# Order of score steps, weighted sums and next-batch pieces in a pair of attention units

### What is the reference?

```python
q, k, v = proj(hs, Wq, bq), proj(at, Wk, bk), proj(at, Wv, bv)   # heads of 16
scores = jnp.clip(jnp.einsum('bhsd,bhtd->bhst', q, k) / scale, -50.0, 50.0)
scores = jnp.clip(jnp.where(attend, scores, -10000.0), -50.0, 50.0)
probs = jax.nn.softmax(scores, axis=-1)
ctx = jnp.einsum('bhst,bhtd->bhsd', probs, v)
delta = rs * (ctx @ Wo.T + bo)             # then a layer norm, and x + tanh(g) * delta
```

### What was edited?

In a pair TensorE now issues both score steps, then both weighted sums of the pair before, then the pieces. ACT issues both exponentials and then its part of the pieces, and DVE both clips and then its part.

```diff
                     for p in range(PAIRS):
                         if units:
                             scores(b, 2 * p, where)
-                        for what in slot(where, p):
-                            piece(what, ring, b)
-                        if units:
                             scores(b, 2 * p + 1, where)
                             for u in (2 * p - 2, 2 * p - 1):
                                 if u >= 0:
                                     weighted(b, u, odd)
                                 elif where != "first":
                                     weighted(b - 1, UNITS + u, 1 - odd)
+                        for what in slot(where, p):
+                            piece(what, ring, b)
...
                         if units:
                             exps(b, 2 * p, where)
+                            exps(b, 2 * p + 1, where)
                         for what in slot(where, p):
                             piece(what, ring, b)
-                        if units:
-                            exps(b, 2 * p + 1, where)
...
                             clip(b, 2 * p, odd)
+                            clip(b, 2 * p + 1, odd)
                         if prep and p == STATS_AT:
                             token_stats(b + 1)
...
                         if p == slot_of(where, ("out", 0)) + 2:
                             delta_norm(b - 1)
-                        if units:
-                            clip(b, 2 * p + 1, odd)
```

### Where does the old version spend its time?

One profiled execution on the slowest core, in us unless ns is written; L12 is line 12 of the kernel. 1 busy time (PEld: TensorE's weight loads), 2 busy tenths in 40 slices (PEclk: granted clock), 3 DMA queues, 4 the chain that ended last, 5 costly groups with the idle time before them and its releaser, 6 DMA issues. The chain is left out here.

```text
span 1683.1 us, 27601 instructions
## 1 busy us (share of the span) xinstructions
PE 1458.7 (87%) x10221; PEld 1036.7 (62%) x10229; DVE 1021.3 (61%) x1848; ACT 872.7 (52%) x1253; POOL 457.1 (27%) x463
## 2 busy tenths in 40 slices
PE   5789999999999999999994589999899998556563
PEld 4556566565666666666642468888688887444342
DVE  4257577675777767777685533333343433588886
ACT  2257566565666666666672233333233332375654
POOL 2110121121121212112012445454355454111211
PEclk8989899898999999999987589999899999777775
DMA  4682855817649276592840611212121210100000
GB/s 122 128 146 82 133 106 95 150 59 137 106 103 157 72 141 114 98 136 85 147 64 20 191 29 28 56 28 56 29 57 28 56 28 0 41 6 12 6 12 13
DMA packets 121635, 129.52 MB, mean 77 GB/s; under 512 B 59221, under 2 KB 101790, under 8 KB 121534
## 3 DMA queue, kind: packets, MB, share of 16 engines
q1 hardware_dynamic: 119998, 123.84, 37.0%
q0 software_dynamic: 1536, 4.33, 0.8%
HBM read 93.51 MB, written 34.62 MB: 76 GB/s over the span
## 5 line engine op out<-in xcount | busy, mean ns | idle before, releaser
L714 ACT ACTIVATE probs<-ps 128x1024 f32<-128x1024 f32 (+1 forms) x416 | 421.0, 1026 | 128.8 <-PE ps L631 128.1
L862 DVE TENSOR_SCALAR probs<-probs,pmax 128x1024 f32<-128x1024 f32 (+1 forms) x416 | 341.4, 825 | 97.0 <-ACT probs L714 89.9
L645 PE MATMUL ps<-probs,vaug 128*32 128x256 f32 (+1 forms) x3328 | 231.8, 394 | 2.5 <-DVE probs L862 2.3
L1358 DVE TENSOR_TENSOR hu<-sg,ps 128x512 f32<-128x512 f32 x96 | 66.0, 688 | 274.9 <-PE ps L1139 274.9
L631 PEld LDWEIGHTS ps<-qstk,kstk 48*128 48x128 f32 (+1 forms) x1664 | 122.9, 185 | 158.1 <-issue 131.7
L631 PE MATMUL ps<-qstk,kstk 48*128 48x256 f32 (+1 forms) x1664 | 207.1, 331 | 11.3 <-ACT probs L714 11.1
L943 POOL TENSOR_TENSOR phisum<-phisum,phi 128x256 f32<-128x256 f32 x96 | 80.4, 837 | 476.5 <-DVE phi L833 476.5
L1419 POOL TENSOR_TENSOR h_lo<-hw,h_hi 128x512 fp32r<-128x512 f32 x96 | 124.3, 1295 | 227.8 <-ACT h_hi L1234 227.8
L1234 ACT CAST h_hi<-hw 128x512 fp32r<-128x512 f32 x96 | 59.5, 620 | 215.8 <-DVE hw L1361 215.8
L509 PE MATMUL ps<-wvk_hi,ctxT 128*128 128x512 f32 (+1 forms) x416 | 157.9, 420 | 2.4 <-DVE ctxT L812 1.9
L1139 PE MATMUL ps<-whi_d,h_hi 128*128 128x256 f32 x392 | 129.4, 330 | 3.7 <-POOL h_lo L1419 3.7
(11 more groups left out here) (270 smaller groups left out, 2835.7 us busy)
## 6 DMA issues: line engine op xcount, KB each, us to landing
kstk<-kparts SPq DMA_DIRECT2D x96, 384.0 KB, 14.2
kparts<-kpart SPq DMA_DIRECT2D x96, 256.0 KB, 3.1
ctx<-ctx SPq DMA_DIRECT2D x27, 512.0 KB, 4.2
raw_g<-L_ffn_w_gate SPq DMA_DIRECT2D x34, 192.0 KB, 2.8
raw_u<-L_ffn_w_up SPq DMA_DIRECT2D x34, 192.0 KB, 3.6
raw_d<-L_ffn_w_down SPq DMA_DIRECT2D x17, 384.0 KB, 4.3
qstk<-qparts SPq DMA_DIRECT2D x96, 64.0 KB, 3.1
qparts<-qpart SPq DMA_DIRECT2D x16, 256.0 KB, 2.5
```

Of the source, the lines that this page charges most:

```text
L645: mm = pe.matmul(ps[32 * j:32 * j + 32, ACC * BANK + g * S:ACC * BANK + (g + 1) * S], vaug[odd][0:n, t, h * VW:h * VW + 32], probs[0:n, u ...
L714: act.activation(probs[0:n, u % PROBS, :], ps[0:n, c:c + 2 * BANK], ACT.Exp).then_inc(exp_done, 1)
L862: dve.tensor_scalar(probs[0:n, u % PROBS, :], probs[0:n, u % PROBS, :], PROB_MIN, pmax[odd][0:n, t:t + 1], ALU.max, ALU.min).then_inc(clip ...
L1358: dve.tensor_tensor(hu[:, :], sg[:, s % 2, :], bank(2), ALU.mult).then_inc(up_read, 1)
```

### How long did it take before?

| | |
|---|---|
| time, median of 3 | 1679.12 us (1667.4 to 1683.85) |
| the profiled execution | 1684.87 us, span 1683.1 us |
| granted TensorE clock, mean | 0.907 |
| TensorE matmul busy | 1458.7 us (87%) |
| TensorE weight load busy | 1036.7 us (62%) |
| DVE busy | 1021.3 us (61%) |
| ACT busy | 872.7 us (52%) |
| exponentials, line 714 | 416 of 1026 ns |
| clips, line 862 | 416 of 825 ns |

### Faster or slower?

Run time went up by 2.2%.

| | before | after |
|---|---|---|
| time, median of 4 | 1681.04 us (1667.4 to 1683.85) | 1714.7 us (1706.24 to 1717.2) |
| ratio, 95% interval | | 1.022 (1.0163 to 1.0276) |
| span of the profiled execution | 1683.1 us | 1704.5 us |
| matmul busy | 1458.7 us (87%) | 1439.1 us (84%) |
| ACT busy | 872.7 us (52%) | 856.2 us (50%) |

The account below looks back on a forecast made before the run. The prediction took TensorE to bound the attention stage: 175 pairs x 0.19 us save 33 us, transfers give back about 2, so 1648 us from 1681.04, between 1628 and 1672.

Parts of the forecast that it names:

- TensorE sets the pace in the attention: Attention stage: TensorE busy 107.42 of 110 us, ACT 69.98, DVE 77.64, so time comes only from TensorE's order.
- Two score steps together save 0.19 us a pair: TensorE, pairs with pieces: two lone score steps take 0.86 us, two together 0.67, saving 0.19 a pair.
- the hand-over from weighted sums to a piece: TensorE in each pair: weighted sums now followed by a piece cost the same 1.00 us as before a score step.
- the 33 forecast: Attention on TensorE: about 25 pairs with pieces in each of 7 batches, 175 x 0.19 = 33 us saved.
- Few new waits: TensorE in attention: score buffers free a pair ahead, weighted sums use the previous pair's clips; no separate size given.
- Transfers that do not get faster: Transfers, unchanged in speed, were to give back about 2 us of the saving.
- The strongest way to the other side: First piece's bank emptied behind both exponentials: 0.4 us wait in 175 pairs, 37 us loss, 1716 us; slower by over 1%: 0.08.

### Why was the prediction wrong?

The forecast was 1648 us, 31 us less than before; measured were 1714.7 us, 34 us more. The main cause of the slower time is a DMA that the diff does not touch. The eviction of the last key chunk on ACT (its copy out of the matmul's bank) waits for the store of the chunk before, whose buffers it uses. That store is issued behind six large reloads on the same queue, and ACT is released some 21 us after the issue in either order (18.5 to 22.1 us before, 20.3 to 22.0 after). The faster TensorE brings ACT there earlier (15.2 to 16.1 us after the issue, before 16.4 to 18.0), so ACT, and the exponentials behind it, stop for 4.5 to 6.6 us a batch, before for 2.1 to 5.1. TensorE then stands for 2.4 to 4.4 us (before at most 0.9 in four batches of seven, 2.4 to 2.8 in three), and afterwards mostly runs at the lower of its two clock levels for some microseconds. With small buffers of its own for the last chunk, the changed kernel took 1657.1 us in place of 1714.7; with that store issued ahead of the reloads it took 1661.6.

Point by point:

- **TensorE sets the pace in the attention: right, but read too simply.** It was busy 107.42 of 110 us in the stretch that the prediction used, but at a granted clock of 0.95. Three batches at such a clock took 107 to 110 us, and four at nearly full clock 103.3 to 103.8. The difference was the same store's stop, in its longer form: with the small buffers the kernel before took 1658.8 us in place of 1678.2, with every batch after the first at 102.8.
- **Two score steps together save 0.19 us a pair, and the hand-over from weighted sums to a piece (work that prepares the next batch, spread over the pairs) costs no more than that to scores: right.** An ordinary pair went from 4.32 to 4.13 us, and the hand-over from 1.00 to 1.01. In batches at full clock TensorE's busy time fell from 102.25 to 98.0 us, some 30 us in seven batches against the 33 forecast. The Trainium skill, TensorEngine Tiling (Array Packing), section Key Properties, says that a change of tiling mode drains TensorE. The trace agrees in direction: a score step uses 48 rows, a weighted sum 32 columns and a piece the whole array, and the new order has one change of these fewer in a pair. That a drain is what the 0.19 us were spent on is not shown.
- **Few new waits, since the weighted sums use clips of the pair before: wrong.** The clips are not all that they need. The first weighted sum of a half batch also needs the copy of the previous half's sums, which DVE makes behind its pieces of the pair before. With the score steps directly ahead of it there was no piece left to cover that: 0.8 to 1.5 us, up to twice a batch. For the clips themselves it waited too, 0.7 us once in each of six batches. Making the copy ahead of DVE's pieces took 10 us off the time when the store's stop was already gone (1657.1 to 1646.8), and 24 with it still there (1714.7 to 1690.3).
- **Transfers that do not get faster give back about 2 us: the step that failed most.** They gave back 38: removing the store's stop is worth 57.6 us in the new order and 19.3 in the old one. The prediction named the kind of cost, but worked the 2 us out from no row and did not look up which wait it was. The waits of the kernel before listed ACT held by this store once a batch, 2.1 to 5.1 us in the profiled execution: 2.1 to 3.2 in the four short batches, and 4.7 to 5.1 in the three long ones.
- **The strongest way to the other side, 1716 us by a wait of 0.4 us for a piece's bank in each pair: the time came out by luck, the mechanism did not.** Ordinary pairs got faster and show no such wait: in seven batches TensorE waited 0.9 us in all for a piece's bank, before 1.7.

In the seven batches of the profiled executions the loss adds up like this. TensorE's idle time grew from 12.0 to 51.0 us: waits for exponentials from 10.2 to 28.1, for the copy of the sums from none to 17.1, for clips from none to 4.0. Its busy time fell by only 15.4 us, where it fell by 27 between the same two orders without the store's stop (713.5 to 686.6 us), as more of the work ran at the lower clock. Together that is 23.7 us more. In the medians the growth of the store's stop is 38.3 us. The sums copy is 10.3 once that stop is gone and 24.4 while it is there, so the two shares depend on which is taken out first.

With both waits gone the new order is 12.0 us faster than the old one with the store's wait gone (1646.8 against 1658.8). So of the 30 us that TensorE's work fell, 12 reach the time even then. Most of the rest goes to shorter waits, 2.5 us a batch in five batches, 0.6 in the old order: for DVE's last read of a bank after the linear-attention summary, for clips, for exponentials and for one more bank copy. How these would be taken out was not tried.

That the clock falls behind a stop is seen in the slices: after the stop of 3.53 us the clock was 0.50, which is 1.2 GHz of 2.4, while matmuls ran back to back. So it was behind six of the seven stops of the changed kernel, for 3 to 14 us, and not behind the shortest (2.38 us); in the kernel before it was so behind all three of 2.4 to 2.8 us, and not behind those of 0.8 to 0.9. The Trainium skill, TensorE: Matmul & The Clock Gate, section HAM oscillation — how this bites in real kernels, describes the same pattern, a wait for a DMA between stretches of matmuls after which they start slow. The trace agrees, though here TensorE waits for the DMA by way of ACT: without the store's stop most batches show a mean clock of 1.00.

### What carries over to other kernels?

When the busiest engine is made faster, list every transfer that another in-order engine waits for inside the loop, and compare when it lands with the time at which that engine will now arrive: a wait of 3 us that costs nearly nothing may become one of 6 that stops the busiest engine. A buffer shared with a small last chunk, or a store queued behind large reloads, is cheaply mended: buffers for 65 columns, or one exchange of two issues, gave 53 to 58 us here. And when work is moved away from between two steps, look at what the second step needs besides the obvious, here the copy that frees its bank.

### What was not expected of the hardware?

One store, of two transfers of 256 KB each, took 21 us from its issue to the release of the engine that waited for it, behind six reloads of 384 KB each on the same queue, where the median of all such transfers was 3.6 us from issue to landing in the same run. Issued ahead of the reloads, its transfers landed after 2.3 and 3.4 us. And a stop's price was more than its length: TensorE's seven stops of 2.4 to 4.4 us are 23 us together, and without them (small buffers for the last chunk) the seven batches took 720.6 us in place of 764.1, 43.5 us less. Stops of 1.47 us in the middle of a batch were not followed by a lower clock; three of 1.32 to 1.33 us a few microseconds after the clock had come back up were.
